# Order of the first FFN's router pieces in a fused transformer layer: statistics, norm, choice, rank and placement

### What is the reference?

```python
x = x + attn_a(_layernorm(x), ...)
x = x + ffn(_layernorm(x), centroids, ln_g, ln_b, w1, b1, w2, b2)
...
def ffn(x):                                   # 2048 tokens, 8 experts, 128 -> 512 -> 128
    aff = x @ centroids.T
    assign = jnp.argmax(aff, axis=1)
    order = jnp.argsort(assign)
    xs, es = x[order], assign[order]
    alpha = sigmoid(aff of the chosen expert)
    for e in range(8):
        h = relu(_layernorm(xs, ln_g[e], ln_b[e]) @ w1[e].T + b1[e])
        ye = xs + h @ w2[e].T + b2[e]         # kept where es == e
    return (alpha * y + (1 - alpha) * xs)[inverse of order]
```

### Which lines change?

Nothing is computed otherwise. On VectorE the token numbers and the statistics of groups 0 and 1 stand ahead of the last `residual_a`, and wait for three of them in place of four; the pieces of the four groups then come in a written-out order, in which `place(0, 0)` stands ahead of `norm(0, 2)`, and each later `place` behind its own `choose` and `count`. On TensorE the `rank` of a group stands ahead of the next group's `affinity`, behind that group's `turn_v`.

```diff
--- before.py
+++ after.py
@@ -873,9 +873,10 @@
             for g in range(NG + 1):
                 if g < NG:
                     turn_v(0, g)
-                    affinity(0, g)
                 if g > 0:
                     rank(0, g - 1)
+                if g < NG:
+                    affinity(0, g)
             totals(0)
             ffn(0)
 
@@ -1151,7 +1152,6 @@
                     weights(1)
                 if r in (3, 5, 7):
                     residual_a((r - 3) // 2)
-            residual_a(NU - 1)
 
             fo = Own(dve, own_f, 1000)
             fo.turn(0)
@@ -1312,22 +1312,33 @@
                         finish(s - 1)
                 finish(NSLOT - 1)
 
-            dve.wait_ge(a_x, NU)
             nc.vector.tensor_copy(view(pack, 2 * D + 1, [[ROW, NT]]), cst[:, C_TOKEN:C_TOKEN + NT])
+            dve.wait_ge(a_x, NU - 1)
             for g in range(2):
                 means(0, g)
                 spread(g)
-            for g in range(NG + 2):
-                if g < NG:
-                    norm(0, g)
-                if g + 2 < NG:
-                    means(0, g + 2)
-                    spread(g + 2)
-                if 0 <= g - 1 < NG:
-                    choose(0, g - 1)
-                    count(0, g - 1)
-                if 0 <= g - 2:
-                    place(0, g - 2)
+            residual_a(NU - 1)
+            norm(0, 0)
+            means(0, 2)
+            spread(2)
+            norm(0, 1)
+            choose(0, 0)
+            count(0, 0)
+            dve.wait_ge(a_x, NU)
+            means(0, 3)
+            spread(3)
+            place(0, 0)
+            norm(0, 2)
+            choose(0, 1)
+            count(0, 1)
+            place(0, 1)
+            norm(0, 3)
+            choose(0, 2)
+            count(0, 2)
+            place(0, 2)
+            choose(0, 3)
+            count(0, 3)
+            place(0, 3)
             tables(0)
             ffn(0)
             dve.wait_ge(in_b, 2 * 16)
```

### What did one profiled run look like?

How to read it: one execution, slowest core, us unless ns; L and a number is a source line. 1 busy time by engine, 2 the same in 40 slices (tenths; PEclk the granted TensorE clock), 3 DMA queues, 4 the chain that set the end, 5 groups by cost and what they waited for, 6 DMA issues and landing times.

```text
span 562.8 us, 10440 instructions
## 1 busy us (share of the span) xinstructions
PE 462.9 (82%) x3500; PEld 363.3 (65%) x3500; DVE 373.5 (66%) x1093; ACT 229.0 (41%) x835; POOL 236.3 (42%) x247
## 2 busy tenths in 40 slices
PE   3957994705989399999999999999999996429893
PEld 2324563605988257787877878777787875329893
DVE  6599976852656279767589585985858762345662
ACT  2620001502534035555466563674645742105441
POOL 5002884471444235524335334562445534123443
PEclk9979998555999689999999999999999997659998
DMA  8999600034464200000000000000000000034560
GB/s 310 403 421 422 269 1 1 24 107 140 132 180 146 78 1 1 2 2 1 1 0 4 0 1 11 20 11 1 2 11 20 12 1 28 10 111 152 160 190 5
DMA packets 21942, 47.73 MB, mean 85 GB/s; under 512 B 3297, under 2 KB 13544, under 8 KB 19458
## 3 DMA queue, kind: packets, MB, share of 16 engines
q1 hardware_dynamic: 18882, 40.73, 20.9%
q0 software_dynamic: 3008, 6.34, 3.3%
HBM read 23.82 MB, written 24.15 MB: 85 GB/s over the span
## 4 chain that ended last, share of the span: by engine, by line
PE 68%; DVE 9%; POOL 9%; DMA 6%; issue 5%; ACT 1%; SPq 0%; POOLq 0%; ACTq 0%; DVEq 0%
PE ps L895 10%; PE ps L924 8%; PE ps L971 8%; PE ps L958 7%; PE ps L840 7%; PE ps L853 6%; PE ps L912 6%; PE ps L902 5%; POOL sum L443 4%; PE ps L930 3%; DMA pv<-in_w 3%; POOL sum L447 2%; PE ps L688 2%; POOL sorted_in L468 2%; PE ps L794 1%
## 5 line engine op out<-in xcount | busy, mean ns | idle before, releaser
L498 POOL TENSOR_TENSOR vT<-vT,prec 128x256 f32<-128x256 f32 (+1 forms) x128 | 103.0, 825 | 145.9 <-DVE prec L1386 145.9
L639 ACT ACTIVATE vT<-ps,nmax 128x128 f32<-128x128 f32 (+1 forms) x256 | 104.9, 433 | 21.1 <-DVE nmax L1378 21.1
L647 ACT COPY prod<-ps 128x384 f32<-128x384 f32 x96 | 42.9, 481 | 111.4 <-PE ps L958 108.3
L1378 DVE TENSOR_REDUCE nmax<-ps 128x2 f32<-128x256 f32 (+1 forms) x128 | 62.3, 550 | 22.4 <-PE ps L930 22.4
L895 PE MATMUL ps<-xnT,wb 128*128 128x256 f32 x256 | 68.0, 389 | 1.7 <-DVE qk L1363 1.2
L958 PEld LDWEIGHTS ps<-cst,vT 128*128 128x128 f32 x384 | 44.8, 141 | 18.8 <-issue 14.0
L639 ACT ACTIVATION_READ_ACCUMULATOR vT<-ps,nmax 128x1 f32 x256 | 56.0, 219 | 0.0
L958 PE MATMUL ps<-cst,vT 128*128 128x128 f32 x384 | 52.8, 274 | 1.8 <-POOL vT L498 1.7
L853 PE MATMUL ps<-w2s,pv 128*128 (+1 forms) x368 | 49.8, 279 | 2.6 <-issue 2.6
L971 PE MATMUL ps<-prod 128*64 128x256 f32 (+1 forms) x512 | 50.0, 339 | 1.4 <-ACT prod L647 1.4
L924 PE MATMUL ps<-qk 64*128 64x128 f32 (+1 forms) x512 | 51.1, 338 | 0.0
(11 more groups left out here) (152 smaller groups left out, 831.4 us busy)
## 6 DMA issues: line engine op xcount, KB each, us to landing
sorted_in<-zero SPq DMA_DIRECT2D x1, 16512.0 KB, 58.9
pv<-in_w SPq DMA_DIRECT2D x30, 259.0 KB, 2.9
pv<-sorted_in SPq DMA_DIRECT2D x46, 129.0 KB, 2.7
wps<-in_w SPq DMA_DIRECT2D x1, 2072.0 KB, 8.5
w2s<-in_w SPq DMA_DIRECT2D x1, 2048.0 KB, 12.9
wb<-in_w_b SPq DMA_DIRECT2D x1, 1536.0 KB, 17.3
xres<-in_x SPq DMA_DIRECT2D x4, 256.0 KB, 3.6
b2s<-in_b SPq DMA_DIRECT2D x1, 512.0 KB, 14.3
```

The costliest lines, as they stand in the source:

```text
L498: last = nc.gpsimd.tensor_tensor(px, px, view(prec, m_at(n, x) + t * 2, [[1, 2], [0, (t + 1) * P]]), ALU.mult)
L639: last = nc.scalar.activation(pb[:, o:o + (t + 1) * P], wide[:, c:c + (t + 1) * P], ACT.Exp, bias=nmax[:, m:m + 1], accum_out=psum[:, m:m ...
L647: nc.scalar.copy(pT[:, c:c + BLOCKS * P], bank[hh][:, 0:BLOCKS * P]).then_inc(b_pa, 1)
L1378: last = nc.vector.tensor_reduce(nmax[:, m:m + 2], view(wide, x * 1024 + t * P, [[512, 2], [1, (t + 1) * P]]), AX.X, ALU.max, negate=True)
```

### How long did it take before?

| | us |
|---|---|
| median of 3 runs | 559.36 |
| lowest, highest | 557.67, 563.07 |
| profiled execution, its own time | 564.56 |
| its span in the profile | 562.8 |

### What was expected?

The kernel was taken as bound by the way to GpSimd's 16 dispatches, then by the dispatches, 1.26 us apart. 7.0 us removed, less what is given back, moves the end about 6.0: 559.4 - 6.0 = 553.4 us, range 551.0 to 556.8.

### Faster or slower?

The change makes the kernel faster by 1.4%.

A forecast was written before the change was run, and what follows sets the result against it.

The forecast's parts named there:

- 7.0 us leave group 0's path: Before the first dispatch: two groups' statistics (4.1 us), norm 2 (1.4) and choose and count 1 (1.5) no longer delay group 0.
- They just fit.: VectorE, last projection of attention a: statistics of groups 0 and 1, about 4.1 us, fit the 4.45 us idle time.
- The 1.0 us given back: Before the first dispatch: choose 0 waits some 0.5 us for affinities; GpSimd's fourth powers hold the dispatch until about 102.1 us.
- Later groups keep up: During the dispatches: groups 1 to 3 have 5 us each, met by their 4 us on VectorE and earlier ranks.
- half sentence: On TensorE's ranks: the earlier ranks, with 4 us on VectorE, let groups 1 to 3 meet 5 us of dispatches each.
- The way to the other side: First FFN: TensorE's clock might rise 7 us later, losing the 6 us gain, at about 560 us or a little more.

### Why was the prediction right?

The main cause is shown: the FFN cannot load before the last of GpSimd's 16 dispatches, they run back to back 1.26 us apart, and the change starts the first of them 6.6 us sooner. It does two groups' statistics while VectorE would stand idle, and takes other groups' work out of the way of group 0. With the change whole but the first dispatch held back by 6.6 us of useless GpSimd work, the time was that of before: ratio 1.0015 [0.997, 1.006], against 0.9864 [0.9823, 0.9905] with the change alone and 0.9868 when it was run again.

- **The time.** Forecast was 6.0 us off 559.4, 553.4 us. Measured were 551.48 us, near the lower end of the stated range (551.0), and a ratio worth 7.6 us (5.3 to 9.9). Counted from the third residual of attention a, so that the executions' own shift of a microsecond or two drops out, the first dispatch came 6.59 us sooner and the FFN's first load 6.7 us sooner.
- **7.0 us leave group 0's path.** The prediction took 4.1 us for the two statistics done while the last projection runs, and 1.4 + 1.5 us for two pieces of VectorE's work, the norm of group 2 and the choice and count of group 1, which no longer stand ahead of place 0 (the step that gives group 0 its rows). With the statistics moved alone the first load came 3.8 us sooner and the kernel took 0.9938 of before; with the new order alone, 2.6 us sooner and 0.9901. By the traces both parts are there: the first is 4.1 less the misfit below, the second 2.9 less a wait of 0.39 us that the whole change does not have. By the times the order alone gained more (5.6 us) than its trace accounts for, and why is open.
- **"They just fit."** They did not, by 0.45 us. The copy of the 16 token numbers, 0.18 us before, took 1.08 us: it ended with a GpSimd addition that was under way, 87.13 against 87.10 us. The statistics then ended at about 91.1 us, when the last projection had been done for some 0.5 us (at 90.55), and from the third to the last residual it was 5.59 us in place of 5.14. Without the copy's extra 0.90 us they would have fitted. Moving the copy did not show this, since another small operation then stood in its place for 0.98 us.
- **The 1.0 us given back.** This is the step that was mis-sized; it was 0.1 us. The search for group 0's experts was to wait 0.5 us for the group's affinities. They were done sooner, since TensorE was still granted its full 2.4 GHz there (8 matmuls in 1.06 us, where they took 1.88 at 1.2 GHz), and the wait vanished; with the new order alone the clock had fallen by then, and the wait was there, 0.39 us. GpSimd's fourth powers were to hold the first dispatch until 0.6 us behind their end. They ended at 101.86 us, 16.4 behind the third residual and so about where they were forecast (16.5), but the dispatch followed 0.16 us behind them. It started 1.10 us behind the end of place 0 (100.92), where it was 0.97 before (107.17 to 108.14), so the powers cost 0.13 us.
- **The sum.** As measured it is 4.1 + 2.9 = 7.0, less 0.45 for the misfit and 0.13 for the powers, 6.4 us; another 0.1 us came from the last residual, which the next operation followed by 0.60 us in place of 0.73. The trace shows 6.59. That the forecast of 6.0 came within 0.6 us of it is in part luck: it gave back 0.9 us too much, and half of that was taken by a misfit that it did not foresee.
- **Later groups keep up, with the earlier ranks.** The prediction had groups 1 to 3 ready before GpSimd asks for them, and they were. The ranks (TensorE's count of the tokens ahead) matter more than its half sentence let on. With each rank put back behind the next group's affinities and the rest of the change in place, the first dispatch slipped by 0.45 us only, but GpSimd ran dry ahead of groups 1 and 2 (1.18 and 1.62 us idle for 0.30), and the first load came 2.35 us later: a third of the gain. Its ratio was 0.9894, too near 0.9864 for the times alone to part them.
- **The way to the other side.** The danger named was that TensorE's clock would rise later in the FFN. It did not: it stood at half during the dispatches as before, and rose some 4 us behind the first transposes of the FFN after (126.40 to about 130 us), 6 us before (132.81 to about 139). That is no gain of the change either, since it was 6 us again when the changed kernel was run once more (126.39 to about 132.4). The Trainium skill, "TensorE: Matmul & The Clock Gate", section "What's actually happening", says that the window in which activity is watched is free-running and does not reset when a kernel starts. The traces agree as far as they go, in that the clock does not fall and rise at the same work in each execution: at the end of attention b it stayed full in one profile of the changed kernel and fell to half in another, and its first to last residual there took 231.3 and 234.1 us.
- **What else the two profiles show.** The clock at the end of attention b is the largest part beyond the dispatches. Of the 13.2 us between the spans, 6.3 have arisen at the FFN's first load (130.60 to 124.32), 1.6 more from there to attention b's first residual (115.8 to 114.2), 3.9 from its first to its last (235.2 to 231.3), where before the clock had fallen, and 1.4 behind it (81.2 to 79.8). The kernel with its dispatch held back had 114.0 and 231.2 us for the two middle pieces too, and no gain in time, so they are not counted as the change's.

### What carries over to other kernels?

Where one engine sends a fixed train of transfers back to back and the next stage waits for the last, only the start of the first counts, as long as the train never runs dry: give the first group's pieces every slot ahead of the others', and check the later groups against the train's pace on every engine that feeds it, not only for the first group. Work put into a wait must fit there with the other engines' work as it is then, not with the durations that it had when they stood idle. Date events from a common landmark near the change: the spans of two profiles differed here by nearly twice what the change is worth.

### What did the runs show of the hardware?

A small single-input operation on VectorE can stand for as long as a GpSimd instruction runs. The copy of 128x16 took 0.18 us with GpSimd idle, and 1.08 or 1.09 us in each of six profiles in which it met GpSimd's addition of 128x1024; it ended with it (87.13 and 87.10 us in the first profile of the change). Moved to where GpSimd was idle it took 0.17 us, and a tensor_scalar of 128x4 that came to lie under GpSimd's next addition, of 128x512, took 0.98 in its place. The statistics' own instructions did not slow down beside either addition: four of them took 0.87 us beside the one of 128x1024 (85.84 to 86.71 us in the profile with the copy moved) and 0.86 beside the one of 128x512 (from 87.04 us after), as they did with GpSimd idle. The Trainium skill, "SBUF — State Buffer", section "Who interferes with whom", says that VectorE's copies and tensor_scalars in a 2-port mode share a port pair with GpSimd, and that the one issued second blocks until the other's instruction has ended; by that rule the copy had to wait, and these traces agree for the additions. For GpSimd's powers of 128x8 they do not: under the first of them (89.28 to 90.93 us after) a tensor_scalar of 128x4 at 90.35 took its usual 0.17 us. The measurement counts here, so in this kernel the holding is shown for the two additions and not for the powers.
